# A gated cross-attention kernel whose scores are made twice, target-major and source-major, in 64-row tiles

## The chip, the cores and the metric

The kernel runs on one core of one Trainium2 chip. The metric is the time of one execution in device microseconds. The core has five engines with a queue each, which run beside one another and wait for one another by semaphores: TensorE (PE in the rows; its weight loads are PEld), VectorE (DVE), ScalarE (ACT), GpSimd (POOL) and SyncE (SP, which only starts DMAs here). TensorE reads the on-chip memory and writes its results into accumulation banks (the kernel has eight, the "ps_..." tiles, 512 float32 columns each).

## What is computed

Thirty-two sequences of 128 tokens of width 128 attend to a context of 128 tokens of width 256, with 8 heads of 16 and a mask on both sides; then a mixture of 8 experts with the best two per token follows. Everything is float32. Cut to what matters:

```python
# attention of one block (src = context, tgt = layernorm(x); both masks are the same)
src_trans = (src @ W_src.T + b_src) * src_mask[:, :, None]
tgt_trans = (tgt @ W_tgt.T + b_tgt) * tgt_mask[:, :, None]
k, v = split(src_trans); q = tgt_trans           # 8 heads of 16
scores = einsum('bthd,bshd->bhts', q, k) / 4
scores = where(src_mask == 0, -inf, scores)
attn = softmax(scores, axis=-1)
tgt_update = einsum('bhts,bshd->bthd', attn, v)
x = x + tanh(g_xattn) * (concat([tgt, tgt_update]) @ W_out.T + b_out)
# mixture of experts on layernorm(x)
probs = softmax(xf @ router_w.T); topv, topi = top_k(probs, 2)
x = x + tanh(g_ffn) * sum over the two chosen experts of topv * (gelu(xf @ w1[e]) @ w2[e])
```

## The kernel before

The kernel has two halves. In the **attention half** it goes through the sequences one by one, in groups of four (GROUP = 4, GROUPS = 8). In the **experts' half** it works on 71 slots of 128 picked rows, each of one expert (`work`), and at the end adds what comes back. The change doesn't touch the work of that second half.

Each engine has a function `step(g, k)` for the attention half, k = 0 to 3, which `each_step` calls for 13 values of g: 8 groups and 5 more in which the pipeline runs empty. The first five are written out, g = 5 to 7 is a hardware loop, and the rest is written out again. Within a step, each stage works on another sequence n = 4 g + k - lag. In what follows a "step" is one pair (g, k).

- LAG_PROJ = 4: TensorE transposes the normalised x (L1051), ScalarE copies it, and TensorE makes K, Q, V and the part of the output projection that needs only x, all in the bank ps_proj (L1098 to L1104). ScalarE brings K (kT, L619) and V (vals, L622) out. VectorE brings out Q with its bias and mask, in two halves of 64 partitions (qT, L963). GpSimd spreads K over the heads: kblk holds, for each of the 8 heads, the keys with all other heads' rows at zero, 128 x 1024 (L524).
- LAG_SCORE = 6: TensorE makes the scores target-major (targets on the partitions, head and source along the columns) in two matmuls of 128 rows x 512 columns, into two banks (L1064). The mask of the sources comes in through one row of qT and kblk that no head of this half uses: qT holds a 1 there, and SyncE writes the penalty into kblk by two small DMAs (`penalise`, L420). VectorE takes the maximum over the sources (rowmax, L917) and subtracts it (prob, L946); for one half in one step of four it makes a negated maximum instead (nmax, L943). ScalarE takes the exponential (L639, or L635 from the bank).
- LAG_PV = 7: TensorE transposes the eight heads' probabilities (L1087), since the product with the values needs the sources on the partitions. ScalarE copies them out (probT, L608), and TensorE multiplies with the values in four 32-column tiles (ps_o, L1142). A column of ones in vals gives the row sums. ScalarE copies the result (oT, L651).
- LAG_O = 8: TensorE transposes it back (L1078) and VectorE divides by the sums (rsum, on, L926, L929).

By groups, with lags in units of g: at LAG_OUT = 3 TensorE transposes the four results (L1072, k=0) and projects them (L1120, k=1), and VectorE adds them to x, takes statistics and normalises (x2n, L981, k=3). At LAG_ROUTE = 4 TensorE transposes (L1113, k=0) and makes the router's logits (L1129, k=2), VectorE finds the two experts (`routing`), and TensorE counts the rows ahead of each token (L1153 to L1161, k=3). Right after that, in the same step, VectorE reads the count in `place_picks` ("place", L847), writes weights and labels (`label`) and works out the positions (`position`). At LAG_SEND = 5 GpSimd sends the rows to their experts' regions by eight indirect DMAs, 3, 3 and 2 of them in k = 0, 1, 2 (L538). These last stages share one bank, ps_tail; so TensorE's transposes in k=0 (L1072) wait until "place" has read it. GpSimd also computes two reciprocal roots (L507, L516) and adds the output bias to x (xs, L548).

What stands on an engine's queue is done strictly in that order; nothing but the code's order decides it.

## Time and profile before

| | us |
|---|---|
| median of 3 runs | 432.59 |
| lowest and highest | 432.23 and 434.95 |
| time of the profiled execution | 436.97 |
| span of the profiled execution (first to last instruction) | 435.1 |
| TensorE busy, matmuls | 341.0 (78% of the span) |
| VectorE busy | 265.5 (61%) |
| GpSimd busy | 250.0 (57%) |
| ScalarE busy | 201.7 (46%) |
| TensorE's mean granted clock | 0.924 |

The shares are averages over stages that differ. The attention half ends near 257 us, where the first expert's rows are fetched; from there to 409 us TensorE works through the slots, and the last 26 us wait for the rows that come back. TensorE's granted clock falls to half of its 2.4 GHz, to 1.2 GHz, between 219 and 262 us, while the pipeline runs empty, and again at the end. A time in a row is in microseconds from the first instruction; the length of a matmul in a row is modelled and longer than the distance at which the next one starts, so distances between starts are what counts. An ordinary float32 matmul leaves two records (the counts behind the x are records), a transpose and a bfloat16 matmul leave one.

### The profile page before, as it was taken

How to read it: one execution, taken by the hardware profiler on the slowest of the kernel's cores; microseconds unless marked ns; L12 is line 12 of the kernel's file. 1: busy time of each engine (PE TensorE's matmuls, PEld its weight loads, DVE VectorE, ACT ScalarE, POOL GpSimd, SP SyncE). 2: the span in 40 equal slices, each digit the busy share in tenths (PEclk: the TensorE clock that was granted, in tenths of full speed). 3: DMA queues.
4: the chain of work that ended last, by engine and by line, in shares of the span. 5: the costliest groups of instructions: out<-in, count | busy, mean ns of one | idle time of the engine just before them, and what ended most of it. 6: DMA issues, size and time to landing. Idle time of an engine off the chain costs nothing.

```text
span 435.1 us, 10251 instructions
## 1 busy us (share of the span) xinstructions
PE 341.0 (78%) x2818; PEld 284.4 (65%) x2819; DVE 265.5 (61%) x981; ACT 201.7 (46%) x498; POOL 250.0 (57%) x302
## 2 busy tenths in 40 slices
PE   1789999998999989898853029889889889899500
PEld 1557676765766667575542019889889889899500
DVE  2658688999999899989754803333333333333154
ACT  2165767666675857666611204434334334344100
POOL 2735445526858768576667834556565565565500
PEclk9999999999999999999955559999999999999955
DMA  7204340202121101011811231222222221222097
GB/s 216 80 25 124 123 123 26 75 16 81 56 69 55 50 31 47 21 41 51 236 45 37 87 83 35 70 67 59 59 61 56 61 70 54 63 63 60 15 345 230
DMA packets 41472, 34.42 MB, mean 79 GB/s; under 512 B 5205, under 2 KB 37335, under 8 KB 41441
## 3 DMA queue, kind: packets, MB, share of 16 engines
q1 hardware_dynamic: 32898, 23.49, 19.0%
q0 software_dynamic: 4320, 8.47, 5.9%
q10 hardware_dynamic: 4224, 2.10, 1.6%
q8 instruction: 14, 0.23, 0.2%
q14 instruction: 16, 0.13, 0.1%
HBM read 22.35 MB, written 12.01 MB: 79 GB/s over the span
## 4 chain that ended last, share of the span: by engine, by line
PE 53%; DVE 19%; issue 12%; DMA 5%; POOL 3%; SPq 3%; ACT 2%; DVEq 1%; POOLq 0%; ACTq 0%
PE ps_score L1202 15%; PE ps_o L1214 7%; PE ps_proj L1214 7%; PE ps_score L1064 6%; PE ps_pT L1087 3%; DVE rowmax L917 3%; DMA maskbc<-picked 2%; POOL rows L538 2%; DVE prob L946 2%; PE ps_proj L1098 2%; PE ps_proj L1102 2%; SPq L491 2%; DVE qT L963 2%; PE ps_o L1142 2%; DMA maskrow<-mask 1%
## 5 line engine op out<-in xcount | busy, mean ns | idle before, releaser
L524 POOL TENSOR_TENSOR kblk<-kT,tables 128x1024 f32<-128x1024 f32 x32 | 60.6, 1894 | 48.1 <-ACT kT L619 48.0
L570 POOL DMA_INDIRECT picked<-yo,xg x71 | 70.6, 994 | 11.8 <-POOL pscratch L561 11.6
L1202 PE MATMUL ps_score<-xt,w1c 128*128 128x128 f32 x568 | 77.1, 280 | 0.0
L538 POOL DMA_INDIRECT rows<-xr,posi x64 | 63.8, 996 | 16.1 <-issue 14.7
L1202 PEld LDWEIGHTS ps_score<-xt,w1c 128*128 128x128 f32 x568 | 70.6, 196 | 0.1
L1064 PE MATMUL ps_score<-kblk,qT 128*128 128x512 f32 x128 | 64.0, 618 | 4.1 <-ACT prob L635 3.2
L688 ACT ACTIVATE probT<-ps_score 128x512 f32<-128x512 f32 x71 | 42.4, 597 | 46.6 <-PE ps_score L1202 46.6
L561 POOL TENSOR_TENSOR pscratch<-minus_half 1x1 f32<-1x1 f32 x95 | 23.6, 248 | 59.6 <-DVE yo L1027 53.7
L608 ACT ACTIVATE probT<-ps_pT 128x512 f32<-128x512 f32 x64 | 34.7, 595 | 35.9 <-PE ps_pT L1087 35.9
L917 DVE TENSOR_REDUCE rowmax<-ps_score 128x4 f32<-128x512 f32 x64 | 41.9, 683 | 7.1 <-PE ps_score L1064 6.3
L1019 DVE COPY w1c<-w1s 128x512 f32 x71 | 31.4, 443 | 18.7 <-PE ps_score L1202 9.9
L1027 DVE TENSOR_SCALAR yo<-ps_proj,xg 128x128 f32<-128x128 f32 x36 | 12.6, 351 | 47.9 <-PE ps_proj L1214 47.9
L639 ACT ACTIVATE prob<-prob 128x512 f32<-128x512 f32 x56 | 33.9, 630 | 10.6 <-DVE prob L946 10.0
L1214 PE MATMUL ps_proj<-w2s,probT 128*128 x288 | 38.1, 275 | 0.0
L1064 PEld LDWEIGHTS ps_score<-kblk,qT 128*128 128x128 f32 x128 | 23.0, 204 | 23.2 <-issue 11.6
L1027 DVE TENSOR_SCALAR yo<-ps_o,xg 128x128 f32<-128x128 f32 x35 | 12.3, 351 | 41.0 <-PE ps_o L1214 41.0
L1214 PE MATMUL ps_o<-w2s,probT 128*128 x280 | 37.0, 275 | 0.0
L946 DVE TENSOR_TENSOR prob<-ps_score,rowmax 128x512 f32<-128x512 f32 x56 | 36.1, 680 | 0.0
L1214 PEld LDWEIGHTS ps_proj<-w2s,probT 128*128 128x128 f32 x288 | 35.1, 192 | 0.1
L1214 PEld LDWEIGHTS ps_o<-w2s,probT 128*128 128x128 f32 x280 | 34.1, 192 | 0.0
L1087 PE MATMUL ps_pT<-ident,prob 128*128 128x128 f32 x256 | 33.2, 273 | 0.0
L1192 PE MATMUL ps_xT<-ident,xg 128*128 128x128 f32 x36 | 10.6, 293 | 25.7 <-DMA xg<-rows 15.4
(133 smaller groups left out, 611.9 us busy)
## 6 DMA issues: line engine op xcount, KB each, us to landing
xg<-rows SPq DMA_DIRECT2D x71, 65.0 KB, 1.9
ctxs<-ctxT SPq DMA_DIRECT2D x32, 128.0 KB, 2.2
xs<-x SPq DMA_DIRECT2D x8, 256.0 KB, 3.0
w1s<-w SPq DMA_DIRECT2D x4, 512.0 KB, 3.5
w2s<-w SPq DMA_DIRECT2D x8, 256.0 KB
w1s<-picked SPq DMA_DIRECT2D x4, 512.0 KB, 6.5
maskbc<-picked SPq DMA_DIRECT2D x4, 512.0 KB, 11.1
out<-xs ACTq DMA_DIRECT2D x8, 256.0 KB, 4.8
```

The costliest lines, as they stand in the source:

```text
L524: nc.gpsimd.tensor_tensor(kblk[:, r, :, :], kT[:, r, :].unsqueeze(1).broadcast_to([128, HEADS, T]), headmask.unsqueeze(2).broadcast_to([12 ...
L538: nc.gpsimd.indirect_dma_start(out=rows, out_offset=bass.IndirectOffsetOnAxis(ap=posi[:, i, pick, b:b + 1], axis=0), in_=xr[:, i, pick, b, ...
L570: nc.gpsimd.indirect_dma_start(out=picked, out_offset=bass.IndirectOffsetOnAxis(ap=xg[:, r, D + 1:D + 2].bitcast(I32), axis=0), in_=yo[:, ...
L608: nc.scalar.activation(flat(probT[:, r, HALF * h:HALF * (h + 1), :]), ps_pT[h][:, :], ACT.Copy).then_inc(s_pTs, 1)
L639: last = nc.scalar.activation(flat(p), flat(p), ACT.Exp, scale=SCALE)
L688: nc.scalar.activation(hid[:, i, :, :], heads(ps_score[i][:, :]), ACT.Gelu).then_inc(f_gelu, 1)
L917: nc.vector.tensor_reduce(rowmax[:, r, HALF * h:HALF * (h + 1)], heads(ps_score[h][:, :]), AX.X, ALU.max).then_inc(s_max, 1)
L946: nc.vector.tensor_tensor(prob[:, r, HALF * h:HALF * (h + 1), :], heads(ps_score[h][:, :]), rowmax[:, r, HALF * h:HALF * (h + 1)].unsqueeze(2)
L1064: nc.tensor.matmul(ps_score[h][:, :], qT[:, r, h, :], flat(kblk[:, r, HALF * h:HALF * (h + 1), :]), start=True, stop=True).then_inc(s_sc, 1)
L1087: last = nc.tensor.transpose(ps_pT[h][:, j * T:(j + 1) * T], prob[:, r, HALF * h + j, :], ident[:, :])
L1202: last = nc.tensor.matmul(ps_score[i][:, c * 128:(c + 1) * 128], w1c[:, i, c * 128:(c + 1) * 128], xt[:, (r - LAG_UP) % XRING, :], start=T ...
L1214: last = nc.tensor.matmul(ps_y[i][:, 0:D], hid[:, i, c, :], w2s[:, e, c, :].rearrange("p o d -> p (o d)"), start=(c == 0), stop=(c == HCH ...
```

## The change

The change makes the scores twice and leaves out the transposes of the probabilities.

- The target-major scores remain, but only for the maxima (LAG_SCORE = 5, one step earlier). They are now two matmuls over 64 rows each, heads 0 to 3 on rows 0 to 63 and heads 4 to 7 on rows 64 to 127, so kblk shrinks to 128 x 512. Each goes to its own bank of ps_ts. The mask is added by two more matmuls of one row, in bfloat16 (`ones_b`, `pen`). GpSimd makes pen from the mask once a group.
- VectorE takes the maxima in one operation over 1024 columns and does nothing else with these scores. There is no subtraction.
- The source-major scores (LAG_ST = 6) are two matmuls over 64 rows with kT as the weights and qblk, which GpSimd spreads over the heads as it does kblk. The maxima are subtracted in the bank by eight matmuls in float32r, a rounded form of float32: the weight is one column of rowmax, repeated 128 times, and what streams is the negated identity.
- ScalarE takes one exponential over 1024 columns straight from the bank into probT, with the mask of the sources as a bias for each partition. The copies and the former exponentials go.
- SyncE's `penalise` goes. kT, qT, kblk, qblk and rowmax have four buffers. qT is written in one operation.
- `place_picks` moves to the head of VectorE's step k=0 of LAG_SEND, with `label` and `position` behind that step's qT; the sends move to k = 1, 2, 3, and ScalarE's copies xr to k=1.
- The hardware loop over the steps is written out.
- Some operations of the setup change: ones_b earlier, the head mask of 4 columns, the negated identity, the mask transposed and turned into a bias; maskrow (one partition, 4096 columns) becomes maskn (32 x 128).

```diff
-LAG_SCORE = 6
+LAG_SCORE = 5
+LAG_ST = 6
-SENDS = (range(0, 3), range(3, 6), range(6, 8), range(0))
+SENDS = (range(0), range(0, 3), range(3, 6), range(6, 8))
...
                     pool.wait_ge(s_k, n + 1)
-                    wait(pool, s_sc, 2 * (n - 1))
+                    wait(pool, s_sc, n - 3)
                     nc.gpsimd.tensor_tensor(
-                        kblk[:, r, :, :], kT[:, r, :].unsqueeze(1).broadcast_to([128, HEADS, T]),
-                        headmask.unsqueeze(2).broadcast_to([128, HEADS, T]),
-                        ALU.mult).then_inc(s_kb, 1)
+                        kblk[:, r, :, :], kT[:, r, :].unsqueeze(1).broadcast_to([128, HALF, T]),
+                        headcol[:, :].unsqueeze(2).broadcast_to([128, HALF, T]), ALU.mult).then_inc(s_kblk, 1)
+                    pool.wait_ge(s_q, n + 1)
+                    wait(pool, s_st, n - 3)
+                    nc.gpsimd.tensor_tensor(
+                        qblk[:, r, :, :], qT[:, r, :].unsqueeze(1).broadcast_to([128, HALF, T]),
+                        headcol[:, :].unsqueeze(2).broadcast_to([128, HALF, T]), ALU.mult).then_inc(s_qblk, 1)
+                G = group(g, 1)
+                if k == 0 and G is not None:
...
+                    nc.gpsimd.tensor_scalar(pen[:, cols], maskbc[:, cols], -1.0, MASKED,
+                                            ALU.add, ALU.mult).then_inc(s_pen, 1)
...
+                    act.wait_ge(s_st, n + 1)
                     wait(act, s_pv, n - 1)
+                    nc.scalar.activation(
+                        probT[:, r, :, :].rearrange("p (i a) t -> p i (a t)", a=2),
+                        ps_st[:, :].rearrange("p (i c) -> p i c", c=2 * T), ACT.Exp, scale=SCALE,
+                        bias=pencol[:, bass.ds(n, 1)]).then_inc(s_exp, 1)
...
+                G = group(g, LAG_SEND)
+                if k == 0 and G is not None:
+                    place_picks(G)
                 n = sequence(g, k, LAG_SCORE)
                 if n is not None:
+                    dve.wait_ge(s_sc, n + 1)
+                    wait(dve, s_st, n - 3)
+                    nc.vector.tensor_reduce(
+                        rowmax[:, (k - LAG_SCORE) % KQ, :],
+                        ps_ts[:, :].rearrange("p (h s) -> p h s", h=HEADS), AX.X,
+                        ALU.max).then_inc(s_max, 1)
...
-                            nc.vector.tensor_tensor(
-                                prob[:, r, HALF * h:HALF * (h + 1), :], heads(ps_score[h][:, :]),
-                                rowmax[:, r, HALF * h:HALF * (h + 1)].unsqueeze(2)
-                                .broadcast_to([128, HALF, T]), ALU.subtract).then_inc(s_cen, 1)
...
+                n = sequence(g, k, LAG_ST)
+                if n is not None:
+                    r = (k - LAG_ST) % KQ
+                    pe.wait_ge(s_max, n + 1)
+                    pe.wait_ge(s_qblk, n + 1)
+                    wait(pe, s_exp, n)
+                    for h, rows_of in enumerate(ROWS):
+                        nc.tensor.matmul(ps_st[:, 512 * h:512 * (h + 1)], kT[rows_of, r, :],
+                                         qblk[rows_of, r, :, :], start=True, stop=False)
+                    for h in range(HEADS):
+                        last = nc.tensor.matmul(ps_st[:, h * T:(h + 1) * T],
+                                                rowmax[:, r, h:h + 1].broadcast_to([128, 128]),
+                                                negident[:, :], start=False, stop=h % HALF == HALF - 1)
+                    last.then_inc(s_st, 1)
                 n = sequence(g, k, LAG_SCORE)
                 if n is not None:
+                    pe.wait_ge(s_kblk, n + 1)
+                    pe.wait_ge(s_q, n + 1)
...
+                    wait(pe, s_max, n)
+                    for h, rows_of in enumerate(ROWS):
+                        nc.tensor.matmul(ps_ts[:, 512 * h:512 * (h + 1)], qT[rows_of, r, :],
+                                         kblk[rows_of, r, :, :], start=True, stop=False)
+                    for h, rows_of in enumerate(ROWS):
+                        first = 64 * h
+                        last = nc.tensor.matmul(
+                            ps_ts[:, 512 * h:512 * (h + 1)], ones_b[first:first + 1, :],
+                            pen[first:first + 1, bass.ds(n * T, T)].unsqueeze(1).broadcast_to([1, HALF, T]),
+                            start=False, stop=True)
+                    last.then_inc(s_sc, 1)
...
-                        for j in range(HALF):
-                            last = nc.tensor.transpose(ps_pT[h][:, j * T:(j + 1) * T],
-                                                       prob[:, r, HALF * h + j, :], ident[:, :])
-                        last.then_inc(s_pT, 1)
```

On TensorE, the step k=1 of a full group stood in this order before:

```order
L1051 MATMUL ps_xT<-ident,xn 128x128
...
L1064 MATMUL ps_score<-kblk,qT 128x512 x2
L1078 MATMUL ps_o<-ident,oT 128x128 x2
...
L1087 MATMUL ps_pT<-ident,prob 128x128 x8
L1098 MATMUL ps_proj<-ctxs,wts 128x128 x2
L1100 MATMUL ps_proj<-xnT,wts 128x128
L1102 MATMUL ps_proj<-wts,ctxs 128x128 x2
L1104 MATMUL ps_proj<-wout_g,xnT 128x128
L1120 MATMUL ps_tail<-wout_g,onT 128x128 x4
L1142 MATMUL ps_o<-probT,vals 32x128 x8
```

and stands in this order in the changed kernel, here in k=3 (k=1 has the output projection ahead of the values product instead of the counting behind it):

```order
L1016 MATMUL ps_xT<-ident,xn 128x128
L1025 MATMUL ps_st<-qblk,kT 128x512 x2
L1028 MATMUL ps_st<-negident,rowmax 128x128 x8
L1042 MATMUL ps_ts<-kblk,qT 128x512 x2
L1046 MATMUL ps_ts<-pen,ones_b 128x512 x2
L1062 MATMUL ps_o<-ident,oT 128x128 x2
L1072 MATMUL ps_proj<-ctxs,wts 128x128 x2
L1074 MATMUL ps_proj<-xnT,wts 128x128
L1076 MATMUL ps_proj<-wts,ctxs 128x128 x2
L1078 MATMUL ps_proj<-wout_g,xnT 128x128
L1116 MATMUL ps_o<-probT,vals 32x128 x8
```

Two score matmuls became four with eight maxima's and two mask matmuls, and the eight transposes are gone.

On GpSimd, the steps k=0 and k=1 of a full group stood like this before (rows is the sends' target):

```order
L524 TENSOR_TENSOR kblk<-kT,tables 128x1024
...
L561 TENSOR_TENSOR pscratch<-minus_half 1x1
L538 DMA rows<-xr,posi 38016x130 x3
...
L507 TENSOR_TENSOR rs<-ve,minus_half 128x4
L511 TENSOR_TENSOR mr<-nm,rs 128x4
...
L524 TENSOR_TENSOR kblk<-kT,tables 128x1024
L561 TENSOR_TENSOR pscratch<-minus_half 1x1
L538 DMA rows<-xr,posi 38016x130 x3
```

and now:

```order
L503 TENSOR_TENSOR kblk<-kT,headcol 128x512
L508 TENSOR_TENSOR qblk<-qT,headcol 128x512
L517 TENSOR_SCALAR pen<-maskbc 128x512
L484 TENSOR_TENSOR rs<-ve,minus_half 128x4
L488 TENSOR_TENSOR mr<-nm,rs 128x4
L503 TENSOR_TENSOR kblk<-kT,headcol 128x512
L508 TENSOR_TENSOR qblk<-qT,headcol 128x512
L552 TENSOR_TENSOR pscratch<-minus_half 1x1
L529 DMA rows<-xr,posi 38016x130 x3
```

The sends left k=0 for the three later steps; qblk stands between kblk and the sends, and pen in k=0.

On VectorE, around the end of a group, x2n and the "place" read stand the other way round, and the position's operations come later in the step k=0. Before:

```order
L847 TENSOR_TENSOR place<-ps_tail,regions 128x32
...
L855 TENSOR_TENSOR placed<-sel,place 128x64
...
L861 TENSOR_REDUCE pos<-placed 128x8
...
L981 TENSOR_SCALAR x2n<-xs,nm,rs 128x128 x4
```

and now:

```order
L943 TENSOR_SCALAR x2n<-xs,nm,rs 128x128 x4
L825 TENSOR_TENSOR place<-ps_tail,regions 128x32
L896 TENSOR_REDUCE rowmax<-ps_ts 128x8
...
L833 TENSOR_TENSOR placed<-sel,place 128x64
...
L839 TENSOR_REDUCE pos<-placed 128x8
```

The read that frees ps_tail now comes behind x2n and ahead of the maximum of the next step.

## Rows read from the trace of the kernel before

**Rows 1.** Busy time by stretch: length, each engine's busy us (instructions), clock, DMA share, GB/s

```profile
core 0: us, PE busy (x) PEld busy (x) DVE busy (x) ACT busy (x) POOL busy (x), PEclk, DMA share, GB/s
...
24.55:51.41 26.86, 25.18 (x215) 17.86 (x214) 19.87 (x55) 19.38 (x55) 11.95 (x9) 1.00 0.33 100
51.41:73.55 22.14, 21.61 (x189) 15.92 (x186) 18.42 (x61) 15.12 (x42) 11.05 (x9) 1.00 0.29 79
73.55:97.93 24.38, 23.30 (x206) 17.27 (x202) 23.34 (x88) 16.17 (x43) 11.19 (x9) 1.00 0.16 46
97.93:123.73 25.80, 23.83 (x206) 17.38 (x204) 24.36 (x101) 17.26 (x45) 19.84 (x20) 1.00 0.20 61
...
149.57:175.30 25.73, 23.80 (x201) 17.31 (x202) 23.90 (x99) 17.22 (x44) 19.24 (x20) 1.00 0.13 40
175.30:201.30 26.00, 23.86 (x207) 17.61 (x205) 23.30 (x89) 16.12 (x42) 18.54 (x18) 1.00 0.09 29
201.30:219.00 17.70, 12.63 (x112) 8.45 (x111) 14.71 (x67) 10.81 (x23) 10.76 (x13) 0.99 0.61 172
219.00:257.20 38.20, 10.63 (x52) 8.24 (x52) 20.69 (x122) 5.82 (x11) 26.87 (x34) 0.50 0.18 59
```

**Rows 2.** Timeline of TensorE, one step k=1: start, us, engine, line

```profile
158.09 0.33 PE L1051 MATMUL ps_xT<-ident,xn 128*128 128x128 f32 x1
158.25 1.88 PE L1064 MATMUL ps_score<-kblk,qT 128*128 128x512 f32 x4
160.04 0.44 PE L1078 MATMUL ps_o<-ident,oT 128*128 128x128 f32 x2
160.31 1.04 PE L1087 MATMUL ps_pT<-ident,prob 128*128 128x128 f32 x8
161.19 0.61 PE L1098 MATMUL ps_proj<-ctxs,wts 128*128 128x128 f32 x4
...
162.53 1.06 PE L1120 MATMUL ps_tail<-wout_g,onT 128*128 128x128 f32 x8
163.51 0.65 PE L1142 MATMUL ps_o<-probT,vals 128*32 128x128 f32 x16
164.09 0.33 PE L1051 MATMUL ps_xT<-ident,xn 128*128 128x128 f32 x1
```

**Rows 3.** Timeline of the step k=0; idle time before and its releaser in brackets

```profile
149.57 0.32 PE L1051 MATMUL ps_xT<-ident,xn 128*128 128x128 f32 x1
...
152.59 0.66 PE L1072 MATMUL ps_tail<-ident,on 128*128 128x128 f32 x4 [0.67 <-DVE place L847]
...
157.51 0.64 PE L1142 MATMUL ps_o<-probT,vals 128*32 128x128 f32 x16 [1.00 <-DVE on L929]
```

**Rows 4.** Groups by line and form, 60 to 200 us: count, busy us, mean ns, idle before

```profile
L524 POOL TENSOR_TENSOR kblk<-kT,tables 128x1024 f32<-128x1024 f32 x22 | 41.7, 1894 | 26.4 <-ACT kT L619 26.3
...
L917 DVE TENSOR_REDUCE rowmax<-ps_score 128x4 f32<-128x512 f32 x46 | 29.6, 682 | 1.2 <-PE ps_score L1064 1.1
L608 ACT ACTIVATE probT<-ps_pT 128x512 f32<-128x512 f32 x46 | 25.0, 594 | 26.7 <-PE ps_pT L1087 26.7
L946 DVE TENSOR_TENSOR prob<-ps_score,rowmax 128x512 f32<-128x512 f32 x38 | 24.5, 680 | 0.0
L639 ACT ACTIVATE prob<-prob 128x512 f32<-128x512 f32 x38 | 23.3, 630 | 9.1 <-DVE prob L946 8.7
...
L963 DVE SCALAR_TENSOR_TENSOR qT<-ps_proj,wts,maskbc 64x128 f32<-64x128 f32 x44 | 15.3, 347 | 3.4 <-ACT vals L622 1.8 <-DVE tw L825 0.7
...
L548 POOL TENSOR_TENSOR xs<-xs,bout_g 128x512 f32 x3 | 3.8, 1280 | 4.7 <-ACT xn L591 4.7
```

**Rows 5.** Timeline of the start, GpSimd

```profile
11.09 3.31 POOL L548 TENSOR_TENSOR xs<-xs,bout_g 128x512 f32<-128x512 f32 x1 [4.50 <-DMA maskrow<-mask]
```

**Rows 6.** Timeline of the tail, VectorE and GpSimd

```profile
233.58 1.11 DVE L981 TENSOR_SCALAR x2n<-xs,nm,rs 128x128 f32<-128x128 f32 x4
...
233.97 1.06 POOL L538 DMA_INDIRECT rows<-xr,posi  x1 [0.16 <-issue]
...
254.20 0.95 POOL L538 DMA_INDIRECT rows<-xr,posi  x1 [0.30 <-issue]
```

181 lines of the change are left out of this document (61 added, 120 removed).

## The prediction

> **What bounds the kernel now.** I read the table of busy time by stretch first [rows 1], because the kernel has two halves and the change touches only one. The experts' half, from 257 us on, stays as it is, and I carry it at its present length. In the attention half TensorE's clock is granted in full up to 219 us, and TensorE is busy 25.2 of 26.9, 21.6 of 22.1, 23.3 of 24.4 us, and then about 23.8 of 25.8 us for each group of four sequences. VectorE is not far behind: 24.4 of 25.8 us. Two engines stand near their limit, so the question is which one a step really waits for.
>
> The timeline of TensorE for one step answers it [rows 2]. The step is the one from 158.09 to 164.09 us, 6.00 us. The next line always starts where the passes of the one before run out: 0.16 to the score matmuls, 1.79 for them, 0.27 for the transposes of oT, 0.88 for the eight of the probabilities, 1.34 for the projections, 0.98 for the output projection, 0.58 for the product with the values. No idle time is printed. So in steps k=1 to 3 TensorE alone sets the pace. Without the output projection a step is 6.00 - 0.98 = 5.02 us.
>
> The step k=0 is different: from 149.57 to 158.09 us is 8.52 us [rows 2, 3]. Its own work is 5.02 plus two sets of four transposes at 0.11, so 5.90. The other 2.6 us are waits, and the rows name VectorE: TensorE waits for "place" ahead of the transposes of on, then for "on" ahead of the values product [rows 3]. VectorE was late there because it had two subtractions, tw and two qT operations in front of "place". So there is one stage where VectorE decides, worth 2.6 us in each of the four full groups (97.93 to 201.30 us).
>
> **The change, part by part.** TensorE, for one sequence. A pass over 512 float32 columns is 1.72/4 = 0.43 us and one over 128 columns is 0.88/8 or 1.34/12 = 0.11 us; an ordinary float32 matmul takes two passes, a transpose one (the counts x4 and x8 in [rows 2] are two score matmuls and eight transposes). Removed: 1.79 of scores and 0.88 of transposes, 2.67 us.
>
> Added: target-major scores, two matmuls in 64-row tiles. No such tile is in this trace; the nearest row is the product with the values, in four 32-column tiles. Its 16 passes would be 16 x 0.11 = 1.76 us in a line, and it takes 0.58 with the way back [rows 2], which is four waves of 0.11 and 0.14 over. Tiles do run at once. So I price the pair at two passes, 0.86 us (bounds: 0.86, and 1.72 if they don't overlap). Source-major scores: the same, 0.86. The mask's rank-1 pair in bfloat16, 512 columns: between 0 and one float32 pass of 0.43; I take half a pass, 0.21. The eight rank-1 products that subtract the maxima, 128 columns, float32r: no float32r row exists. If it takes two passes like the projections, 8 x 0.22 = 1.79; one pass like the transposes, 0.88; half a pass, 0.44. I take 0.88: it is the row with one pass of a 128-column weight and 128 columns of float32, which this is in size.
>
> Then there are the changes of tile shape. Today a step has two: into the 32-column tiles, which start 0.09 after the passes before them run out (162.53 + 8 x 0.11 = 163.42, and the row stands at 163.51), and back, the 0.14 above. In the changed order there are five more: into 64-row tiles, out for the maxima, in again, into the mask's small tiles, out for oT. At 0.09 to 0.14 each that is 0.5 to 0.7; I take 0.6 (bounds: 0 if a row tile needs no such gap, and 0.7). The Trainium skill says of this, in "TensorEngine Tiling (Array Packing)", Key Properties, that changing the tiling mode, not just the tile, drains TensorE; the trace agrees, with 0.09 and 0.14 us.
>
> Sum: 0.86 + 0.86 + 0.21 + 0.88 + 0.6 = 3.41, against 2.67 removed: +0.74 us of TensorE for each sequence. In 29 steps (sequences 3 to 31) TensorE sets the pace, so +21.5 us.
>
> VectorE, for one sequence: two reductions of 0.68 become one over 1024 columns (0.68 to 1.37), the two subtractions of 0.68 go, two qT operations of 0.35 become one (0.35 to 0.70) [rows 4]. It loses some 1.8 us of about 6, so 7 us of 24 in a group. That gives no step of k=1 to 3 anything, since TensorE is full there. It does give back k=0: "place" now stands at the head of VectorE's step, ahead of the maximum, and after x2n (1.1 us), while TensorE has a values product, the maxima and both scores to do (over 3.5 us) before it needs it. I give back 2.0 of the 2.6 us, four times: -8.0. The groups before them leave TensorE idle for 1.7, 0.5 and 1.1 us [rows 1]; half of that returns, -1.5.
>
> ScalarE loses two copies and two exponentials (0.59 and 0.63 each, [rows 4]) for one exponential over 1024 columns, not over the sum of these. It was busy 17 of 25.8 us and nothing waited for it in these steps: worth nothing on the path.
>
> GpSimd: kblk, 1.89 us over 1024 columns, becomes kblk and qblk over 512 each. Half the row is 0.95; a product over 512 columns without broadcast along the heads is 1.28 [rows 4]. So 0 to +0.7 a sequence, and pen adds 0.95 to 1.28 a group. I take 1.05 each, and +1.9 in a group: 19.2 to 19.8 becomes 21.1 to 21.7, and the idle time between its DMAs (0.3 each, eight of them) makes 24, under the new group of 27. The chain that could be late is projection, kT, kblk, target-major score, since the score moves from two steps behind the projection to one. The cover is the values product 0.58, xT 0.16, source-major scores and maxima with their switches about 2.0: 2.7 us, for kT 0.4, starts 0.3 and kblk 1.05, 1.8 us. It is hidden with 0.9 to spare; when sends hold the queue up by more than 0.9, TensorE waits for the rest. That is why I left 0.6 of a wait in each group. The penalty DMAs on SP go; SP held nothing up.
>
> Start: xs waited to 11.09 us for the slow one-partition maskrow transfer and then took 3.31 us, against 1.28 later [rows 4], which delayed the second projection [rows 5]. Both go, about -2; the first target-major score now waits for kblk, qblk and pen one after the other (about +3 at the low clock). I take +0.5.
>
> Tail: GpSimd sends 16 blocks of rows nearly back to back from 233.6 us on, each about 1.3 us, after VectorE's position; in the change x2n (1.11 us) stands ahead of "place" [rows 6]: +1.1. The last softmax has fewer hops (no subtraction, transposes and copies after the exponential): about -1.5. Together -0.4.
>
> Unrolling costs nothing I can see: the first and the last of the loop's three groups take 25.80 and 25.73 us and the unrolled one after them 26.00 [rows 1].
>
> Total: +21.5 - 8.0 - 1.5 + 0.5 - 0.4 = +12.1 us. The profiled execution spans 435.1 us and its own time is 436.97, which is 4.4 above the median of 432.59; the difference is put on the median: **444.7, forecast 445 us**.
>
> **The rivals.**
> A. Cheap passes (ends on the other side). If float32r takes half a pass for 128 columns, the maxima cost 0.44, and the net is +0.30 a sequence: 29 x 0.44 = 12.8 less, 432 us. If row tiles also change shape for nothing, another 0.6 x 29 = 17 less, 415. It decides from a sequence price of 3.0 us: below that the added passes are less than the 9.5 us of waits they replace. For it: the projections' two passes hint that ordinary float32 is the slow form. Against: no row has a 128-column float32 weight placed faster than 0.11. Chance 0.31: about 0.18 for well below the time before, the rest near it.
> B. The maxima take two passes each, like every float32 matmul here: +0.91 x 29 = +26, 471 us. Chance 0.12.
> C. The tiles overlap only in part. With the 64-row pairs at 1.12 instead of 0.86 it is +0.26 x 2 x 29 = +15, 460 us; with none, +50, 495 us. Against it: four waves in [rows 2], without a remainder. Chance 0.07. The Trainium skill, "TensorE: Matmul & The Clock Gate", Part 3, Measured speedup vs the span model, gives 3.07 times for four row tiles, 77% of ideal; an estimate from this page for two is the 1.12 above. No row tile is in this trace.
> D. GpSimd becomes the bound: kblk and qblk at 1.28 each and pen at 1.28 or more, its queue 27 us or more with its waits. Each group is then a little over 27.5 instead of 26.8, +5: 450 us. For it: 19.8 of 25.8 us busy now, in order, and twice as many operations in front of the sends. Chance 0.06.
> My forecast: 0.44.
>
> **How the numbers follow.** About 1% is what a measurement of this kernel tells from no change; that is 4.3 us. Slower: the forecast and B, C, D, less a sliver of the forecast that falls within 1%: 0.65. A is split at 428.3: 0.18 faster, and with that sliver 0.17 same. Range: the low end inside A where only float32r or only the shape changes are cheap (445 - 17 = 428), the high end short of B's full price, 468. The likeliest case alone is 438 to 452.
>
> **What would show it.** Right: TensorE steps of k=1 and 2 last about 6.7 us and a full group 26 to 27.5; VectorE's busy time in a group falls to about 17; the two 64-row matmuls' passes start in pairs within some 10 ns; the maxima's passes start 0.11 apart; the wait for "place" is gone; the stretch after 257 us is only shifted. Wrong: passes of the maxima 0.05 or 0.22 apart, the tile changes without a gap, or a wait for kblk or qblk in every step.

## The result, and the profile after

The changed kernel takes **457.56 us** (median of 10 runs, 455.69 to 458.24), the kernel before 433.93 us (median of 10 runs, 432.23 to 434.95). The ratio is 1.0545, with a 95% interval from 1.0523 to 1.0567: slower by 5.5%, or 23.6 us. The forecast was 445, so the direction was right, and the size was half of what came. Of the runs below, one of x1_one_tile (468.15 us) was in a slower state of the chip and stands outside that run's ratio; the median of its other three is 463.75 us.

The profiled execution of the changed kernel spans 456.2 us, against 435.1 before. Busy time by stretch, after; the columns are those of [rows 1]. The stretches begin and end with the transposition of a sequence's xn, so that they hold the same sequences as those of before: 3 to 7, two of the full groups, and the last group with sequences.

```profile
core 0: us, PE busy (x) PEld busy (x) DVE busy (x) ACT busy (x) POOL busy (x), PEclk, DMA share, GB/s
27.82:58.95 31.13, 30.22 (x246) 18.70 (x244) 12.00 (x36) 13.82 (x33) 13.51 (x15) 1.00 0.28 90
...
112.67:140.44 27.77, 27.03 (x231) 17.85 (x228) 20.07 (x84) 12.58 (x30) 18.68 (x22) 1.00 0.18 54
140.44:167.69 27.25, 26.99 (x231) 17.85 (x228) 19.20 (x84) 12.58 (x30) 20.75 (x25) 1.00 0.21 59
...
194.94:222.30 27.36, 27.10 (x232) 17.92 (x229) 17.85 (x72) 11.61 (x27) 19.56 (x23) 1.00 0.42 120
```

Against [rows 1]: a full group takes 27.25 us instead of 25.8, and TensorE is busy for 26.99 of them. VectorE fell from about 24 to 19 or 20 us in a group and ScalarE from 17 to 12.6. GpSimd rose from about 19.5 to 20.75. So the change took work from VectorE and ScalarE, and gave it to TensorE, which had the least room.

The waits of TensorE between 27.82 and 222 us, after: engine, destination, line, releaser, and then the us in total, the times, and the longest.

```profile
PE ps_ts L1042 <- POOL pen L517: 0.9, 2, 0.6
PE ps_tail L1056 <- DVE place L825: 0.5, 1, 0.5
```

These are the waits that the view names in 194 us. One is smaller: in the steps k=1 the target-major score starts 1.22 us after the maxima (175.88 to 177.10) and not 1.04, and the step takes 7.10 us (174.56 to 181.66); with pen made earlier (x3 below) it takes 6.91. The waits of [rows 3] are gone, but for one of 0.5 us for "place". So are four waits, 3.2 us in all, that TensorE had before between 24 and 98 us for ScalarE's exponential from the bank (L635). And yet the kernel is slower, so the loss lies in TensorE's own work. Here is its timeline, a step k=2 after:

```profile
181.66 0.33 PE L1016 MATMUL ps_xT<-ident,xn 128*128 128x128 f32 x1
181.91 1.13 PE L1025 MATMUL ps_st<-qblk,kT 64*128 64x512 f32 x4
182.97 1.11 PE L1028 MATMUL ps_st<-negident,rowmax 128*128 128x128 f32 x8
184.01 1.13 PE L1042 MATMUL ps_ts<-kblk,qT 64*128 64x512 f32 x4
185.07 0.39 PE L1046 MATMUL ps_ts<-pen,ones_b 1*128 1x512 bf16 x2
185.39 0.44 PE L1062 MATMUL ps_o<-ident,oT 128*128 128x128 f32 x2
185.66 0.61 PE L1072 MATMUL ps_proj<-ctxs,wts 128*128 128x128 f32 x4
...
188.57 0.33 PE L1016 MATMUL ps_xT<-ident,xn 128*128 128x128 f32 x1
```

and the same step k=2 of the kernel before, which follows on [rows 2]:

```profile
164.09 0.33 PE L1051 MATMUL ps_xT<-ident,xn 128*128 128x128 f32 x1
164.25 1.88 PE L1064 MATMUL ps_score<-kblk,qT 128*128 128x512 f32 x4
165.97 0.38 PE L1078 MATMUL ps_o<-ident,oT 128*128 128x128 f32 x2
166.19 1.04 PE L1087 MATMUL ps_pT<-ident,prob 128*128 128x128 f32 x8
167.06 0.61 PE L1098 MATMUL ps_proj<-ctxs,wts 128*128 128x128 f32 x4
...
169.97 0.33 PE L1051 MATMUL ps_xT<-ident,xn 128*128 128x128 f32 x1
```

Read the starts, since the durations contain a pass's way through the array. From xT to the projections it was 167.06 - 164.09 = 2.97 us, and it is 185.66 - 181.66 = 4.00 us: **+1.03 us for a sequence, where the prediction had +0.74**. The whole step went from 5.88 to 6.91, which is the same +1.03.

The starts also say where it lies. Two 64-row tiles with their two passes each take 1.06 from start to start, twice, not 0.86; the eight maxima 1.04, not 0.88; the mask's pair 0.32, not 0.21; xT 0.26 (0.25 by the rounded starts), not 0.16; the transposes of oT 0.27, not 0.22. The excess over plain passes is 0.20 + 0.20 + 0.16 + 0.11 + 0.10 + 0.05 = 0.82 us, the price of five changes of tile shape. The removed part was 1.72 (164.25 to 165.97) + 0.87 (166.19 to 167.06) = 2.59. So 0.86 + 0.86 + 0.88 + 0.21 + 0.82 - 2.59 = +1.04.

Why a change of shape costs that much shows in the first score matmul. Its passes start in pairs, one pass in each tile, and these rows give the starts, from the timeline of very short stretches:

```profile
52.97 0.70 PE L1025 MATMUL ps_st<-qblk,kT 64*128 64x512 f32 x2
...
53.50 0.60 PE L1025 MATMUL ps_st<-qblk,kT 64*128 64x512 f32 x2
54.03 0.33 PE L1028 MATMUL ps_st<-negident,rowmax 128*128 128x128 f32 x1
```

Now the whole account, by stretches with the same sequences. The prediction's terms are put in the same stretches, 13, 12 and 4 of its 29 sequences.

| stretch, before and after | before | after | difference | predicted | of it TensorE's 1.03 a sequence | the rest |
|---|---|---|---|---|---|---|
| start to sequence 3 (24.55; 27.82) | 24.55 | 27.82 | +3.3 | +0.5 | | +3.3 |
| sequences 3 to 15 (to 97.93; 112.67) | 73.38 | 84.85 | +11.5 | +8.1 | +13.4 | -1.9 |
| sequences 16 to 27 (to 175.30; 194.94) | 77.37 | 82.27 | +4.9 | +2.9 | +12.4 | -7.5 |
| sequence 28 to the first expert's rows (to 257.2; 278.2) | 81.90 | 83.26 | +1.4 | +0.6 | +4.1 | -2.7 |
| sum | 257.2 | 278.2 | +21.1 | +12.1 | +29.9 | -8.8 |

The last row's difference lies in the last group, 26.00 to 27.36 us; from there to the first expert's rows it is 55.9 us in both.

The experts' half took 177.9 us before and 178.0 after. The profiled execution of before took 436.97 us and that of after 458.06, +21.1; the other 2.5 us of the 23.6 come from the first of these lying 3.0 us above its median and the second 0.5.

At the start, TensorE after (idle time and its releaser in brackets):

```profile
10.90 0.28 PE L1008 MATMUL ps_tail<-ident,maskn 32*128 32x32 f32 x1 [1.40 <-DMA maskn<-mask]
...
11.96 1.22 PE L1072 MATMUL ps_proj<-ctxs,wts 128*128 128x128 f32 x4 [0.37 <-ACT xnT L591]
...
18.32 1.52 PE L1042 MATMUL ps_ts<-kblk,qT 64*128 64x512 f32 x4 [3.22 <-POOL pen L517]
```

TensorE, which takes its work in order, stood before the mask's transpose until a DMA landed. The first projection started at 11.96 us, where before it started at 9.79. Then the first target-major score waited 3.22 us for pen, the last of three GpSimd operations in a row (kblk, qblk, pen).

### The profile page after: what moved, and what is told of

Its sections match the earlier page's. It is cut to its first block, busy times and chain, and to the rows that moved or that the text cites. A ratio compares the mean times of both kernels' runs of the same rounds, so it can differ in the third digit from the quotient of the medians.

```text
span 456.2 us, 9976 instructions
## 1 busy us (share of the span) xinstructions
PE 367.1 (80%) x3011; PEld 287.3 (63%) x3012; DVE 219.2 (48%) x853; ACT 166.3 (36%) x378; POOL 257.3 (56%) x341
## 4 chain that ended last, share of the span: by engine, by line
PE 68%; issue 12%; POOL 6%; DMA 5%; DVE 5%; SPq 2%; ACT 0%; POOLq 0%; DVEq 0%
PE ps_ts L1176 14%; PE ps_proj L1188 7%; PE ps_o L1188 7%; PE ps_ts L1042 6%; PE ps_st L1025 6%; PE ps_st L1028 6%; PE ps_o L1116 3%; PE ps_proj L1072 2%; DMA maskbc<-picked 2%; POOL rows L529 2%; PE ps_proj L1076 2%; PE ps_ts L1046 2%; PE ps_tail L1103 2%; PE ps_tail L1094 2%; SPq L469 2%
## 5 line engine op out<-in xcount | busy, mean ns | idle before, releaser
L1176 PE MATMUL ps_ts<-xt,w1c 128*128 128x128 f32 x568 | 77.3, 280 | 0.0
L503 POOL TENSOR_TENSOR kblk<-kT,headcol 128x512 f32<-128x512 f32 x32 | 33.3, 1039 | 67.7 <-ACT kT L613 67.7
L1176 PEld LDWEIGHTS ps_ts<-xt,w1c 128*128 128x128 f32 x568 | 70.6, 196 | 0.3 <-ACT xt L660 0.2
L896 DVE TENSOR_REDUCE rowmax<-ps_ts 128x8 fp32r<-128x1024 f32 x32 | 39.2, 1224 | 56.6 <-PE ps_ts L1046 56.6
L667 ACT ACTIVATE probT<-ps_ts 128x512 f32<-128x512 f32 x71 | 42.4, 597 | 46.9 <-PE ps_ts L1176 46.9
L552 POOL TENSOR_TENSOR pscratch<-minus_half 1x1 f32<-1x1 f32 x95 | 24.1, 254 | 55.9 <-DVE yo L989 54.1
L600 ACT ACTIVATE probT<-ps_st,pencol 128x1024 f32<-128x1024 f32 x32 | 35.7, 1114 | 40.4 <-PE ps_st L1028 40.4
L981 DVE COPY w1c<-w1s 128x512 f32 x71 | 31.4, 443 | 21.4 <-PE ps_ts L1176 12.6
L1042 PE MATMUL ps_ts<-kblk,qT 64*128 64x512 f32 x128 | 36.5, 645 | 4.7 <-POOL pen L517 4.1
L1025 PE MATMUL ps_st<-qblk,kT 64*128 64x512 f32 x128 | 36.1, 641 | 0.0
L989 DVE TENSOR_SCALAR yo<-ps_proj,xg 128x128 f32<-128x128 f32 x36 | 12.6, 350 | 48.2 <-PE ps_proj L1188 48.2
L1028 PE MATMUL ps_st<-negident,rowmax 128*128 128x128 f32 x256 | 35.4, 281 | 0.0
L508 POOL TENSOR_TENSOR qblk<-qT,headcol 128x512 f32<-128x512 f32 x32 | 33.3, 1040 | 2.4 <-DVE qT L926 2.4
```

The lines of the kernel that those rows point to most:

```text
L503: nc.gpsimd.tensor_tensor(kblk[:, r, :, :], kT[:, r, :].unsqueeze(1).broadcast_to([128, HALF, T]), headcol[:, :].unsqueeze(2).broadcast_to ...
L508: nc.gpsimd.tensor_tensor(qblk[:, r, :, :], qT[:, r, :].unsqueeze(1).broadcast_to([128, HALF, T]), headcol[:, :].unsqueeze(2).broadcast_to ...
L600: nc.scalar.activation(probT[:, r, :, :].rearrange("p (i a) t -> p i (a t)", a=2), ps_st[:, :].rearrange("p (i c) -> p i c", c=2 * T), ACT ...
L667: nc.scalar.activation(hid[:, i, :, :], heads(ps_score[i][:, :]), ACT.Gelu).then_inc(f_gelu, 1)
L896: nc.vector.tensor_reduce(rowmax[:, (k - LAG_SCORE) % KQ, :], ps_ts[:, :].rearrange("p (h s) -> p h s", h=HEADS), AX.X, ALU.max).then_inc( ...
L1025: nc.tensor.matmul(ps_st[:, 512 * h:512 * (h + 1)], kT[rows_of, r, :], qblk[rows_of, r, :, :], start=True, stop=False)
```

## Experiments

Four questions: do the row tiles overlap, and what does a change of shape cost; what do the other passes cost; what did the start cost; and which part of the change gave back the waits of k=0? Runs x1 to x4 are beside a kernel before of 434.42 us, y1 to y4 beside 433.86, z1 to z4 beside 434.04.

**One tile instead of two.** Of each pair of 64-row score matmuls only the first is left, so half of the heads have no scores.

```
-                    for h, rows_of in enumerate(ROWS):
+                    for h, rows_of in enumerate(ROWS[:1]):
```

> The changed kernel with the second 64-row matmul of each pair left out, for the target-major and for the source-major scores (heads 4 to 7 then have no scores; their maxima and mask matmuls remain). Theory S (the two tiles run at once, and what was under-priced is the change of tile shape, with a first weight load that nothing hides): nothing is won, 456 to 458 us, and the two passes of the one tile still start 0.53 apart, then 0.43 to the end. Rival C (two tiles that run together slow each other, so a pass takes 0.53 instead of 0.43): the passes start 0.43 apart and about 4 x 0.1 x 30 = 12 us go, 445 us. If the tiles didn't overlap at all it would be 50 us less.

Measured: 464.49 us (459.23 to 468.15), ratio 1.0622 (1.0557 to 1.0687). TensorE's timeline of a step k=2:

```profile
197.94 1.12 PE L1025 MATMUL ps_st<-qblk,kT 64*128 64x512 f32 x2
198.99 1.11 PE L1028 MATMUL ps_st<-negident,rowmax 128*128 128x128 f32 x8
200.03 1.12 PE L1042 MATMUL ps_ts<-kblk,qT 64*128 64x512 f32 x2
```

Half of the passes (x2, not x4), and the same distances: 1.05, 1.04, and 1.05 us to the mask's pair at 201.08. So the second tile costs nothing, and rival C, tiles that overlap in part, falls. The Trainium skill, "TensorE: Matmul & The Clock Gate", Part 3, Measured speedup vs the span model, has 77% of the ideal for four row tiles; for two, with passes of 0.43 us, this run shows all of it.

The total was missed: I expected no change and it rose by about 6 us (463.75 against 457.56), and by 7 between the profiled executions. The busy time by stretch shows where, first of this kernel and then of the changed one:

```profile
20.00:30.00 10.00, 10.00 (x30) 5.76 (x28) 1.80 (x4) 1.81 (x4) 2.04 (x2) 0.50 0.04 13
```

```profile
20.00:30.00 10.00, 10.00 (x58) 6.79 (x56) 3.55 (x6) 3.66 (x10) 3.57 (x4) 0.88 0.09 26
```

TensorE was granted the low one of its two clocks, 1.2 GHz, from 20 to 30 us, and 30 instructions passed instead of 58. Sequence 3 began at 32.58 us instead of 27.82. Later it fell again, to 0.70 over 70 to 80 us and to 0.83 over 120 to 130 us: one step there took 10.63 us where it took 7.54, and one 9.02 where it took 7.39. Both times it fell behind a wait of 0.5 us (for pen, and for "place") that the changed kernel has too, without the fall. The other steps are as they were. That the missing work made the clock lower is not shown; this is one trace, and the four runs lie 9 us apart.

**The target-major scores next to the source-major ones.** The maxima go behind the mask's pair, and this pair is made in 64-row tiles too, over 64 rows, so that a masked source's penalty is 64 times as large, which the maximum doesn't see. Five changes of shape become two, since ps_st, ps_ts and pen then have one shape.

```
-                            ps_ts[:, 512 * h:512 * (h + 1)], ones_b[first:first + 1, :],
-                            pen[first:first + 1, bass.ds(n * T, T)].unsqueeze(1).broadcast_to([1, HALF, T]),
+                            ps_ts[:, 512 * h:512 * (h + 1)], ones_b[rows_of, :],
+                            pen[rows_of, bass.ds(n * T, T)].unsqueeze(1).broadcast_to([64, HALF, T]),
```

> The changed kernel with all 64-row work in one run: source-major scores, target-major scores, the mask matmuls as 64-row matmuls too (64 rows of ones times 64 rows of the penalty), and the eight maxima products behind them. Two changes of tile shape in this part instead of five. Theory S: each change saved is worth 0.09 of gap plus 0.05 to 0.10 of an unhidden first load; three fewer give about 0.4 to 0.5 us a step, 12 to 15 us in all: 442 to 446 us. Rival C: only the gaps of 0.09 go, 0.27 a step, 8 us: 449 us.

Measured: 452.63 us (452.44 to 454.26), ratio 1.0431 (1.0404 to 1.0458), 4.9 us under the changed kernel.

```profile
180.00 1.13 PE L1025 MATMUL ps_st<-qblk,kT 64*128 64x512 f32 x4
180.96 1.02 PE L1037 MATMUL ps_ts<-kblk,qT 64*128 64x512 f32 x4
181.82 0.38 PE L1040 MATMUL ps_ts<-pen,ones_b 64*128 64x512 bf16 x2
182.13 1.11 PE L1049 MATMUL ps_st<-negident,rowmax 128*128 128x128 f32 x8
```

The second pair of scores follows in the same shape and takes 0.86, as the prediction had it, instead of 1.06; the first one, behind the change, takes 0.96 (180.00 to 180.96). The step fell from 6.91 to 6.48 us. That is the price of three changes of shape, shown by itself: -0.43 us, as expected, in a step without waits. But over the kernel it gave 5 us and not the 12 to 15 expected. The target-major score now comes 1.1 us earlier in the step, and in most steps k=1 it waits for GpSimd's pen, here between 100 and 205 us:

```profile
PE ps_ts L1037 <- POOL pen L517: 4.6, 4, 1.2
```

Between 27 and 222 us these waits are 8.9 us, seven times. Pen stands behind kblk and qblk in GpSimd's step k=0. The cover that the prediction had counted for kblk, TensorE's time in the maxima, covered pen too; with the maxima behind the scores it was gone. Sequence 3 also began later, at 29.58 us instead of 27.82.

**The start as before.** The mask's transpose is moved from TensorE's setup to step k=0 of the second group, GpSimd's pen from the head of a group to the end of the one before it, and bout_g ahead of the wait for the tables.

```
-            pe.wait_ge(s_tables, 32)
-            nc.tensor.transpose(ps_tail[:, D:D + BATCH], maskn[:, :], ident[0:BATCH, 0:BATCH]
-                                ).then_inc(s_maskT, 1)
...
+                if isinstance(g, int) and (g, k) == (1, 0):
+                    pe.wait_ge(s_tables, 32)
+                    pe.wait_ge(s_setup, 3)
+                    nc.tensor.transpose(ps_tail[:, D:D + BATCH], maskn[:, :], ident[0:BATCH, 0:BATCH]
+                                        ).then_inc(s_maskT, 1)
```

> The changed kernel with the setup in another order: the mask's transpose on TensorE and its bias on VectorE come after the first projection, the output bias is finished before VectorE waits for the tables, and GpSimd makes pen one step earlier, ahead of the first kblk. Theory: the first projection starts near 9.8 us instead of 12.0, and the first target-major score no longer waits for pen; 2.5 to 3.5 us less, 454 us. Rival (the start is hidden behind a transfer that comes later anyway): no change, 457.5 us.

Measured: 451.01 us (449.56 to 453.86), ratio 1.04 (1.0351 to 1.0448), 6.5 us under the changed kernel.

```profile
9.84 1.22 PE L1069 MATMUL ps_proj<-ctxs,wts 128*128 128x128 f32 x4 [0.36 <-ACT xnT L590]
...
14.32 1.13 PE L1039 MATMUL ps_ts<-kblk,qT 64*128 64x512 f32 x4 [1.21 <-POOL kblk L503]
...
23.86 0.27 PE L1013 MATMUL ps_xT<-ident,xn 128*128 128x128 f32 x1
```

The first projection is back at 9.84 us, pen is no longer waited for, and sequence 3 starts at 23.86 us, 4.0 earlier than in the changed kernel and 0.7 earlier than before. So the start did cost what the account says, +3.3, and nothing in the idea of the change makes it do so. I had expected about 3 us for it. Of the 2.5 us beyond the start's 4.0, 1.5 came in the steps after it, with pen in its new place: sequence 31 is at 210.3 us instead of 215.8, 5.5 earlier, and a step k=1 takes 6.91 us instead of 7.10.

**Only the new places of the work, on the old scores (two runs).** The kernel before gets the unrolled loop, the labels and rows a step later, the sends shifted by one, and "place" at the head of VectorE's step k=0; in the second run "place" stays where it was, in k=3.

```
-SENDS = (range(0, 3), range(3, 6), range(6, 8), range(0))
+SENDS = (range(0), range(0, 3), range(3, 6), range(6, 8))
...
+                G = group(g, LAG_SEND)
+                if k == 0 and G is not None:
+                    place_picks(G)
```

> The kernel before, scores and probability transposes untouched, with only the change's scheduling part: the loop written out, place at the head of VectorE's step k=0, label and position behind that step's qT, the sends in k=1 to 3, xr in k=1. Theory P (the order of VectorE's queue made TensorE wait 2.6 us in each full group, and this part alone gives most of it back): 4 x 2 to 2.5 us less than before, 424 to 427 us. Rival V (the wait went because VectorE lost the subtractions, not because place was moved; with them it is as late as it was): 433 to 436 us.

> The kernel before with the scheduling part of the change, but place read where it was, in k=3 ahead of x2n; only label and position move behind the next step's qT, with the sends and xr as in the change. The run with place at the head of k=0 was 10 us slower than the kernel before and TensorE waited 7.7 us for place in four groups. Theory: that loss was place standing behind x2n on a late VectorE, so here the wait for place is the old one or less, and the small operations after it no longer delay on: 430 to 434 us. Rival (writing the loop out, or the later sends, cost the 10 us): 440 us or more.

Measured: 444.83 us (444.62 to 448.9), ratio 1.027 (1.0217 to 1.0322), with "place" at the head, and 439.57 us (438.29 to 440.83), ratio 1.0144 (1.0107 to 1.0181), with "place" kept. Neither theory of the first run had that (424 to 427 or 433 to 436 us), nor the theory of the second (430 to 434). TensorE's longest waits between 100 and 205 us, of the first and of the second:

```profile
PE ps_tail L1064 <- DVE place L837: 7.7, 4, 2.2
PE ps_score L1056 <- ACT prob L625: 5.6, 3, 1.9
```

```profile
PE ps_score L1056 <- ACT prob L625: 5.6, 3, 2.0
PE ps_tail L1064 <- DVE place L837: 2.3, 3, 0.8
```

With the old scores the new order gives back little of the waits of k=0: from sequence 20 on that step takes 8.3 us in the first run and 8.05 in the second, against 8.5 to 8.6 before and 6.87 in the changed kernel. So it wasn't the place at the head of the step that emptied k=0. With two subtractions a step VectorE is late all the same.

What makes both runs slower in the full groups lies in the step k=3, 7.2 to 7.4 us where it took 5.3 to 5.5. There the scores wait for ScalarE's exponential from the bank, and this for VectorE's nmax (second run):

```profile
114.24 2.17 DVE L933 TENSOR_SCALAR nmax<-rowmax 128x4 f32<-128x4 f32 x1
114.50 1.89 POOL L514 TENSOR_TENSOR kblk<-kT,tables 128x1024 f32<-128x1024 f32 x1
```

An operation of 4 columns took 2.17 us; before, it took 0.16 to 0.22 in these groups. It ended 0.03 us after GpSimd's kblk. In the traces of before and of these two runs nmax was slow nine times, 1.8 to 2.2 us, and each time it ended within 0.04 us of kblk's end. In the kernel before it met kblk once (90.66 us); in the new order it does so in three of the four full groups, and once ahead of them. The changed kernel has no nmax.

What emptied k=0, then? Besides the order, two things changed: VectorE lost the subtractions, and TensorE's step got 1.03 us longer, which gives VectorE more time. No run separates them; y1 below, where TensorE is shorter again (and VectorE has one operation more), brings the waits for "place" back.

**The unrolled loop alone.** The kernel before, with nothing but its loop of three groups written out.

```
-    for g in range(STEADY):
...
-    with eng.Fori(STEADY, GROUPS) as g:
...
-    for g in range(GROUPS, DRAINED):
+    for g in range(DRAINED):
```

> The kernel before with nothing but its loop over the steps written out. Theory: nothing, 433 to 435 us, so the 6 us that the scheduling part with place kept in k=3 cost lie in the order of label, position, sends and xr. Rival U (written out, the engines fetch code that the loop had at hand): 438 us or more.

Measured: 433.4 us (429.18 to 434.38, 10 runs), ratio 0.9983 (0.9948 to 1.0017). Unrolling costs nothing here, as the prediction said, so the 5.7 us above are those of the order of label, position, sends and xr.

**"place" back in k=3, on the new scores.** The changed kernel, with that one call moved ahead of x2n in k=3.

> The changed kernel with place read in k=3, ahead of x2n, as before. In the changed kernel TensorE waited for place once in four groups (0.5 us). Theory (VectorE has time enough now, the place of place no longer matters): 456.5 to 458 us, no change. Rival (the tail gains, where x2n of 1.1 us stood ahead of place and GpSimd's last 16 sends): 455 us or less.

Measured: 455.0 us (454.47 to 456.09), ratio 1.0507 (1.0457 to 1.0557): 2.5 us under the changed kernel, where I expected none; but the two intervals of the ratio overlap (1.0457 to 1.0557 and 1.0523 to 1.0567). Of the 2.5, 0.65 lie before the first expert's rows (277.56 us against 278.21); the rest I can't place, so whether the call's place is worth anything here stays open. The wait for "place" (0.5 us) is the only named one that it removed.

**bfloat16 for the target-major scores.** kblk, and a second copy of qT, are rounded to bfloat16; they only serve the row maximum.

```
-        kblk = sb("kblk", [128, KQ, HALF, T])
+        kblk = sb("kblk", [128, KQ, HALF, T], BF16)
+        qTb = sb("qTb", [128, KQ, T], BF16)
```

> The changed kernel with the target-major scores, which serve the maxima alone, in bfloat16: GpSimd writes kblk as bfloat16 and VectorE writes a second, bfloat16 copy of qT. Theory S: a bfloat16 matmul leaves one pass of about 0.21 us for 512 columns (the mask pair in the changed kernel: 0.32 with its change of shape) instead of two of 0.43, so 0.65 us a step go where TensorE sets the pace: 30 x 0.65 = 19 us, 438 us, with VectorE's added 0.35 us a step hidden. Rival G (GpSimd, 21 of 27 us busy and slower in writing bfloat16, takes over): 445 us or more, with waits for kblk.

Measured: 440.05 us (439.6 to 440.97), ratio 1.0149 (1.0113 to 1.0185), 17.5 us under the changed kernel.

```profile
195.87 0.39 PE L1047 MATMUL ps_ts<-kblk,qTb 64*128 64x512 bf16 x2
196.19 0.39 PE L1051 MATMUL ps_ts<-pen,ones_b 1*128 1x512 bf16 x2
```

One pass a tile instead of two, and 0.32 us from start to start instead of 1.06. The step k=2 took 6.18 us, -0.73. "place" is waited for again (4.0 us between 100 and 205 us): TensorE got shorter, and VectorE has the copy qTb more to make.

**bfloat16 for the maxima.** negident and rowmax in bfloat16 instead of float32r.

```
-        negident = sb("negident", [128, 128], F32R)
+        negident = sb("negident", [128, 128], BF16)
...
-        rowmax = sb("rowmax", [128, KQ, HEADS], F32R)
+        rowmax = sb("rowmax", [128, KQ, HEADS], BF16)
```

> The changed kernel with rowmax and the negated identity in bfloat16, so the eight products that subtract the maxima are bfloat16. Theory W (a pass of 128 columns in float32r takes 0.11 for its columns; bfloat16 halves that): starts 0.055 apart, 0.45 us a step, 14 us less, 443 us. Rival L (the 128-column weight load sets the 0.11): unchanged, 457 us.

Measured: 447.67 us (447.49 to 448.17), ratio 1.0324 (1.029 to 1.0359), 9.9 us under the changed kernel.

```profile
150.65 0.62 PE L1028 MATMUL ps_st<-negident,rowmax 128*128 128x128 bf16 x8
151.20 1.13 PE L1042 MATMUL ps_ts<-kblk,qT 64*128 64x512 f32 x4
```

The eight take 0.55 us from start to start instead of 1.04, and the passes start 0.056 us apart instead of 0.111. So the rate that rival A had hoped for exists, but in bfloat16, not in float32r. The step fell by 0.49 us; waits for pen, 5.2 us between 27 and 222 us, took a part back, and sequence 3 began 0.8 us later; so it is not at 443.

**All of them together, in three stages.** First the start, the grouping, both bfloat16 edits, and VectorE's "on" ahead of its row maximum. Then kblk is made by ScalarE instead of GpSimd, as four activations with a scale of a head each. Then "place" back in k=3.

```
+                    for j in range(HALF):
+                        last = nc.scalar.activation(kblk[:, (k - LAG_PROJ) % KQ, j, :],
+                                                    kT[:, (k - LAG_PROJ) % KQ, :], ACT.Copy,
+                                                    scale=headcol[:, j:j + 1])
```

> The changed kernel with all of it: the 64-row work in one run, the setup's new order with pen a step earlier, the target-major scores and the maxima in bfloat16, and VectorE's on ahead of the maximum. Theory S: TensorE loses 0.45 + 0.65 + 0.45 us a step and the start 6 us, 457.5 - 46 - 6 = 405 us if TensorE stayed the bound; GpSimd's 21 us and its gaps put a floor of 23 to 24 us under a group, so about 412 us, under the kernel before (434). Rival: waits for GpSimd or VectorE in every step eat it, 430 us or more.

> The combined kernel (418.0 us) with kblk made by ScalarE in four activations of 128 columns instead of by GpSimd. There TensorE waited 8.3 us for kblk in four groups, and GpSimd was the late engine. Theory G (GpSimd is the bound of the full groups): 1.04 us a sequence leave its queue, the waits for kblk go, 1.5 to 2 us a group and less before, 408 to 411 us. Rival (place and sel_b, VectorE's, take over): 415 to 418 us.

> The same with place read in k=3 ahead of x2n. TensorE waited 5.0 us for place in the combined kernel, where x2n took 0.84 us each beside a busy GpSimd. Theory: those waits go as well, 1 us a group, 404 to 408 us. Rival (VectorE waits for TensorE's count then, and x2n comes later, which TensorE's transposes of x2n wait for): the same as with place at the head, 408 to 411 us.

Measured: 418.0 us (416.47 to 420.15), ratio 0.9625 (0.9585 to 0.9666); then 408.9 (408.38 to 410.3), 0.9445 (0.9399 to 0.9492); then **405.03 (402.69 to 405.9), 0.9329 (0.9276 to 0.9382)**. The first missed its 412, and its longest waits between 100 and 205 us name the step to take next (a third, for sel_b of VectorE, is 3.0):

```profile
PE ps_ts L1039 <- POOL kblk L505: 8.3, 9, 1.4
PE ps_tail L1060 <- DVE place L827: 5.0, 5, 1.4
```

GpSimd's kblk was waited for most, VectorE nearly as long, and ScalarE had room (12.6 us busy of 27 in a group of the changed kernel). In the third stage only small waits are left between 100 and 185 us; the longest of them, and then TensorE's scores and maxima:

```profile
PE ps_ts L1043 <- POOL pen L537: 1.5, 3, 0.5
```

```profile
130.08 1.13 PE L1031 MATMUL ps_st<-qblk,kT 64*128 64x512 f32 x4
131.04 0.38 PE L1043 MATMUL ps_ts<-kblk,qTb 64*128 64x512 bf16 x2
131.26 0.38 PE L1046 MATMUL ps_ts<-pen,ones_b 64*128 64x512 bf16 x2
131.57 0.62 PE L1055 MATMUL ps_st<-negident,rowmax 128*128 128x128 bf16 x8
132.03 0.61 PE L1064 MATMUL ps_tail<-ident,on 128*128 128x128 f32 x4
```

Scores, mask and maxima take 1.95 us from start to start (130.08 to 132.03), where in the changed kernel they took 3.48 (181.91 to 185.39), and the scores and transposes of before 2.59. Scores made twice then cost TensorE less than scores made once and eight transposes did. This kernel is 6.7% faster than before and 52 us under the changed one.

## Why the prediction was right and where it was wrong

- **The bound: right.** TensorE alone sets the pace of k=1 to 3, and what the change adds to it goes into the time one for one; it is busy for 26.99 of 27.25 us now.
- **Passes: right, all of them.** 0.86 for each pair of 64-row scores (x2 shows the clean value, x1 the full overlap), 0.88 for the maxima (0.111 a pass), 0.21 for the mask's pair. Rivals A, B and C fell. The signs that I gave came so too, or nearly: 6.91 us in k=2 (6.7), 27.25 in a group (26 to 27.5), the passes in pairs within 0.01 us. VectorE's busy time fell only to 19 or 20 us, not to 17: x2n, for one, takes 0.52 us each instead of 0.34 (123.7 to 149.5 us).
- **Changes of shape: the step that failed.** "At 0.09 to 0.14 each that is 0.5 to 0.7; I take 0.6": it was 0.82. I had read the price off the gap in front of the 32-column tiles, and off a remainder behind them. In the 64-row tiles the first pass after a change is itself 0.10 us longer, and that stands in no gap. It lay outside the bounds (0 to 0.7), and the 0.22 missing are 6.4 us with 29 sequences. The Trainium skill's rule that a change of mode drains TensorE ("TensorEngine Tiling (Array Packing)", Key Properties) agrees with the rows, for the part ahead of the pass.
- **The removed part: 2.59, not 2.67.** I had read a step k=1, whose scores take 1.79 us to the next row; in k=2 it is 1.72 (164.25 to 165.97), which is the four passes of 0.43 that I had counted myself. The 0.07 is a wait too short to be printed. The transposes at 160.04 come right behind ScalarE's copy, which ends at 159.99:

```profile
159.61 0.38 ACT L651 ACTIVATE oT<-ps_o 128x256 f32<-128x256 f32 x1
```

  With this, the sequence's +0.74 became +1.03, 8.4 us over 29.
- **The waits given back: right in kind, small in size.** I gave back 8.0 + 1.5, and the tail's 0.4; the account has 12.1 in the same places. The waits of k=0 went almost wholly, 2.5 us a group where I had given back 2.0 of 2.6. But part of the reason was wrong. I wrote that it comes because "place" stands at the head of VectorE's step; with the old scores (x4) that step stays at 8.3 us, and with the new ones (z2) it is as short without the move. It is VectorE's lighter queue and TensorE's longer step, in shares that no run separates. That the number came near is in part luck.
- **The start: +0.5 was wrong, it was +3.3.** I had priced xs and the chain to the first target-major score, but left out the mask's transpose, which stands in TensorE's order ahead of the first projection and waits for a DMA until 10.90 us. x3 took 4.0 us off this stretch. Only the 3 us for the chain of kblk, qblk and pen were seen (3.22 measured).
- **GpSimd: right.** kblk and qblk 1.04 us each (I took 1.05), pen 0.62 (I took 0.95 to 1.28), 20.75 in a group where I had 21.1 to 21.7. Rival D did not come in this kernel, but GpSimd was waited for as soon as TensorE was shortened (x2, y3).
- **Unrolling nothing, the tail about nothing: right,** the first by z1, the second by the 55.9 us in both kernels; the experts' half was only shifted. ScalarE's relief I had put at nothing. In the full groups that holds but for 0.12 us in k=1, for oT; in the three groups before them TensorE's idle time was a wait for ScalarE's exponential (3.2 us), so the term of -1.5 came near the account's -1.9 with no cause named, and that is luck.

In sum: +8.4 from the price of a sequence, +2.8 from the start, and about 2.2 more given back than forecast, which makes +9.0 over the forecast's +12.1, and so the +21.1 between the two profiled executions. The waits given back beyond the forecast hid a fifth of the two misses.

## What to carry to other kernels

Where TensorE has no idle time, count the changes of tile shape in a step before you count passes: each costs the gap and a longer first pass, and work of one shape belongs together, as long as what it needs is ready that early. An edit that relieves other engines and loads the full one loses by what it adds, less the waits that go; the same edit gains when the added work is made in a type that takes one pass, where that precision is enough (here only the row maximum needs those scores). In an engine's fixed order, ask of every setup instruction ahead of the first real one which DMA it waits for. And a small VectorE operation that lies on a chain is not small when it meets a long one of GpSimd: look at its duration in each place where it stands.
